# Capsule routing over 200 items: table pieces of 32 partitions by 2048 columns

### What is the reference?

```python
item_emb = lut[seq]                       # 512 x 200 rows of 128, table of 12500 rows
u = (item_emb @ s_w + s_b).reshape(b, s, K, HIDDEN).transpose(0, 2, 1, 3)   # K = 4
capsule_b = zeros((b, K, s))
for _ in range(3):
    capsule_b = where(m == 0, -10000.0, capsule_b)
    c = softmax(capsule_b, axis=1)
    v = squash(einsum('bks,bksd->bkd', c, u))
    capsule_b = capsule_b + einsum('bksd,bkd->bks', u, v)
w = softmax(einsum('bd,bkd->bk', lut[seq[:, -1]], v), axis=-1)
final = einsum('bk,bkd->bd', w, v)
score = final @ emb_table.T               # 512 x 12500
```

### What does the change do?

A chunk is loaded in four pieces as before, of the same bytes and into the same places. Piece k was all 128 partitions of the k-th quarter of the chunk's columns (512 columns, 2 KB in one run). It is now partitions 32k to 32k + 31 of all of the chunk's columns (2048 columns, 8 KB in one run). The two smaller kinds of chunk (400 and 165 columns for each capsule slot) are cut likewise. The waits ahead of each piece, the issuing engine and the semaphores are the same.

```diff
+        def columns_of(j):
+
+            at, size = chunk(j)
+            return slice(K * at, K * (at + size))
+
+        def rows_of(k):
+
+            return slice(k * P // K, (k + 1) * P // K)
...
                     sp.wait_ge(rows_landed[ahead % (ROWS_UNDER_WAY + 1)], 16 * (ahead // (ROWS_UNDER_WAY + 1) + 1))
-                    sp.dma_start(tableT_sb[:, items_of(j, k)], tableT[:, items_of(j, k)]).then_inc(chunk_landed[j], 16)
+                    sp.dma_start(tableT_sb[rows_of(k), columns_of(j)], tableT[rows_of(k), columns_of(j)]).then_inc(chunk_landed[j], 16)
```

### Where does the old version spend its time?

The page is one execution under the profiler, slowest core; times in us unless marked ns, Lnnn a source line. Parts: engine busy times, 40 slices in busy tenths (PEclk is TensorE's granted clock), DMA queues, the critical chain, the costliest instruction groups (busy, mean ns, idle before and its releaser), DMA issues.

```text
span 125.3 us, 2376 instructions; the slowest of 8 cores (96.9 to 125.3 us)
## 1 busy us (share of the span) xinstructions
PE 70.4 (56%) x874; PEld 45.0 (36%) x874; DVE 46.6 (37%) x181; ACT 27.4 (22%) x88; POOL 36.8 (29%) x39
## 2 busy tenths in 40 slices
PE   0029980100043000207697889989599799989920
PEld 0015760000032000104475767576496393523300
DVE  2874010000050000005505595679876558141410
ACT  4231210100100000101024121321523242486220
POOL 6648786867667834730000000000000000000000
PEclk9999999555555555555555555799855555999998
DMA  0601277988874655777100000000000000426581
GB/s 16 186 31 37 46 192 155 236 193 188 180 178 121 133 152 150 234 176 155 24 0 0 5 0 0 5 3 0 0 8 5 0 0 5 158 90 237 215 318 32
DMA packets 7556, 12.09 MB, mean 97 GB/s; under 512 B 1377, under 2 KB 2913, under 8 KB 7538
## 3 DMA queue, kind: packets, MB, share of 16 engines
q1 hardware_dynamic: 5616, 8.78, 25.4%
q0 software_dynamic: 1056, 1.57, 6.9%
q10 hardware_dynamic: 866, 1.52, 3.5%
HBM read 9.23 MB, written 3.20 MB: 99 GB/s over the span
## 4 chain that ended last, share of the span: by engine, by line
PE 33%; another core or an unknown queue 30%; DVE 15%; issue 8%; DMA 4%; ACT 3%; POOL 3%; DVEq 0%; ACTq 0%; POOLq 0%
PE logits_ps L922 8%; PE sums_bank L922 8%; PE capsules_bank L922 7%; PE turned L922 6%; PE turned L1003 3%; DVE exact L736 3%; DMA exact<-in_table,index 2%; DVE exact L742 2%; DMA seq<-in_seq 1%; POOL exact L515 1%; DVE partsT L753 1%; PE sums_bank L1041 1%; DVE proj_rest L762 1%; POOL newest L512 1%
## 5 line engine op out<-in xcount | busy, mean ns | idle before, releaser
L521 POOL DMA_INDIRECT exact<-in_table,index x32 | 31.9, 996 | 15.6 <-issue 13.3
L1003 PE MATMUL turned<-ident,exact 128*128 128x128 bf16 x96 | 10.3, 275 | 18.2 <-ACT partsT L577 12.3
L1003 PEld LDWEIGHTS turned<-ident,exact 128*128 128x128 bf16 x96 | 8.0, 124 | 20.7 <-issue 20.0
L922 PE MATMUL logits_ps<-exact,ident 128*128 128x512 bf16 (+1 forms) x8 | 4.2, 523 | 18.7 <-DVE exact L742 11.9
L742 DVE TENSOR_TENSOR exact<-exact,logits_ps 128x512 f32<-128x512 f32 (+1 forms) x8 | 5.0, 619 | 23.4 <-remote 18.9
L753 DVE COPY partsT<-turned 128x384 f32<-128x384 f32 x8 | 4.4, 553 | 19.9 <-remote 18.6
L577 ACT COPY partsT<-turned 128x384 f32<-128x384 f32 x8 | 3.8, 478 | 31.1 <-remote 23.8
L922 PE MATMUL turned<-tableT_sb,final 128*32 128x512 f32 (+2 forms) x88 | 10.4, 594 | 0.0
L922 PEld LDWEIGHTS logits_ps<-exact,ident 128*128 128x128 bf16 x8 | 1.0, 126 | 20.1 <-issue 18.4
L736 DVE TENSOR_TENSOR exact<-exact 128x512 f32<-128x512 f32 (+1 forms) x10 | 5.8, 580 | 3.6 <-DMA exact<-in_table,index 3.4
L922 PEld LDWEIGHTS sums_bank<-coef_parts,exact 128*128 128x128 bf16 x192 | 5.6, 103 | 2.0 <-DVE coef_parts L817 1.7
(11 more groups left out here) (132 smaller groups left out, 110.3 us busy)
## 6 DMA issues: line engine op xcount, KB each, us to landing
tableT_sb<-in_tableT SPq DMA_DIRECT2D x20, 256.0 KB
scores<-outst SPq DMA_DIRECT2D x7, 256.0 KB, 2.1
tableT_sb<-in_tableT SPq DMA_DIRECT2D x4, 200.0 KB
scores<-outst ACTq DMA_DIRECT2D x3, 256.0 KB, 2.7
exact<-in_table,index POOLq DMA_INDIRECT x32
scores<-outst SPq DMA_DIRECT2D x2, 200.0 KB, 2.1
tableT_sb<-in_tableT SPq DMA_DIRECT2D x4, 82.5 KB, 2.7
params<-in_params ACTq DMA_DIRECT2D x1, 322.0 KB
```

Source lines behind the costliest of these rows:

```text
L521: gather = nc.gpsimd.indirect_dma_start(out=exact[:, n, 0, :], out_offset=None, in_=table, in_offset=bass.IndirectOffsetOnAxis(ap=index[:, ...
L922: return nc.tensor.matmul(out_, lhsT, rhs, start=start, stop=stop, skip_group_check=True)
L1003: last = nc.tensor.transpose(dst[:, j * P:(j + 1) * P], part(g * TILES + pair * PAIR + j // X_PARTS, j % X_PARTS), ident16[:, :])
```

### How fast was the old version?

| what | value |
|---|---|
| median of 3 runs | 126.83 us (126.15 to 126.84) |
| the profiled execution's own time | 126.88 us |
| its span, core 3 | 125.3 us |
| spans of cores 0, 1, 2, 3 | 119.7, 124.7, 120.7, 125.3 us |
| spans of cores 4, 5, 6, 7 | 98.4, 96.9, 97.6, 98.1 us |
| TensorE, VectorE, ScalarE, GpSimd busy | 56%, 37%, 22%, 29% of the span |
| DMA queue 1 (SyncE) | 5616 packets, 8.78 MB, 25.4% of 16 engines |
| DMA queue 0 (GpSimd) | 1056 packets, 1.57 MB, 6.9% of 16 engines |
| first start of a product with the table | 104.2 us |

### What was predicted before the run?

The prediction took the table-load stretch on the slow die, paced by gathers, to bound the kernel. An earlier load end takes 2.5 us off 126.8, giving 124.3 us, with a range of 99 to 134 us.

### What happened to the run time?

The kernel now needs 6.6% less time.

The change made the kernel faster: the ratio to the kernel before is 0.934, with a 95% interval of 0.930 to 0.939. That is 6.6%, or about 8.3 us of 126.8. The changed kernel's times scatter more, from 118.6 to 127.9 us around a median of 124.6 (before: 126.2 to 127.1, median 126.8), so by the medians the gain is only 2.3 us; the ratio compares the least disturbed runs, the profiled one among them (118.6 us).

The account below looks back on a forecast made before the run.

Parts of the forecast that it names:

- the bound: On core 3, the table-load stretch bounds the kernel: VectorE idles 18.9 and 18.6 us, ScalarE 23.8 us, with inputs there.
- what presses on the engines: During the table load on the slow die: how long and how hard that load presses is what counts.
- fewer packets: Queue 1, table load: 2688 fewer packets at 91 ns each may free part of the DMA engines' time.
- the gathers: They pace the table load; the last starts 5.3 us later than undisturbed, and 2 to 3 us come back.
- The strongest way to the other side: Table load: 8 KB runs to 32 partitions delay gathers another 5 us and more, about 133 us; slower by over 1%: 0.32.
- The term of the sum: End of the table load: 2.5 us earlier, and the kernel's end follows, 126.8 - 2.5 = 124.3 us.
- The stretch after the load: The rest of the kernel after table pieces are issued, from 57.5 us to 125.3 us: 67.8 us.

### Why was the prediction right in its direction and wrong in its size and its path?

**The main cause of the outcome.** On one die, GpSimd's dense indirect gathers (1.00 us each, mostly 0.27 us apart) hold up the other engines, by single waits of 10 to 20 us. Pieces written to 32 neighbouring partitions relieve this: the slowest core goes from 125.3 us to 117.0 in the profiled runs. That the narrow band brings the gain, and not the longer runs, is shown: 123.9 us with 2 KB runs in the band, 128.4 with 8 KB runs on every fourth partition, 127.3 before. That the gathers make the hold-up is shown too: with the gathers left out and plain loads in their place the kernel took 96.9 us against 128.3, with no long die. How the one acts on the other is argued. The likely path is that the band makes gathers land later and so spreads them out. With the band kept and two more gathers allowed under way, the gain was gone: 128.3 us against 128.3, on a chip on which the change itself was not run. With the old wide pieces and gathers spread to one in 2.28 us, no wait ended with "remote" on any of the eight cores, though the time stayed at 126.9 us since the last gather then starts near 80 us.

What the band does not do is free the engines pause by pause. The seven profiles with a long die hold, on its cores and between 12 us and the last gather, 134 waits of over 3 us of VectorE and ScalarE that end with "remote" or "issue". Of these, 22 end in a pause of over 0.4 us of the same core's GpSimd; by the share of the time that such pauses take up, chance alone would give 21.

GpSimd's idle time ahead of its gathers orders the slowest cores of the profiled runs only roughly:

| kernel | pieces | idle before gathers | span of the slowest core |
|---|---|---|---|
| two more gathers under way | narrow, 8 KB | 14.6 us | 126.1 us |
| every fourth partition | wide, 8 KB | 15.0 us | 126.6 us |
| before | wide, 2 KB | 15.6 us | 125.3 us |
| table behind the gathers | wide, 2 KB | 13.9 us | 124.6 us |
| the change, run again | narrow, 8 KB | 15.9 us | 121.8 us |
| the change | narrow, 8 KB | 18.0 us | 117.0 us |
| narrow band, 2 KB runs | narrow, 2 KB | 18.2 us | 114.9 us |

The kernel with the table behind the gathers has the least idle time and is not the slowest, so the sum does not decide. GpSimd's waits for a gather to land are a part of it: 0.6 us on the slowest core before, 6.5 us after the change, 0.9 us when the change was run again, which gained less (121.8 us). Why the changed kernel's times scatter from 118.6 to 127.9 us is not shown.

**Right in the main: the bound.** The prediction said that the stretch of the table load bounds the kernel on the long die, by waits that end with "remote" although the inputs are there, and that the other die shows what is possible without them (core 5, 96.9 us). In the run without indirect gathers the cores took 90.5 to 94.8 us. The inputs were not there all the time, though: of VectorE's 18.9 us the product that it needed came only at 24.40 us, which leaves 10.5 us without a reason, and of ScalarE's 18.2 us 12.3 us were left after TensorE's products were done at 38.17. Only VectorE's 18.6 us were idle with the input ready nearly from the start.

**Wrong: what presses on the engines.** It said "what counts is how long and how hard the table load presses". With the whole table load moved behind the gathers the waits stayed, up to 20.7 us long, at a DMA share of 0.14; the kernel took 126.5 us against 127.3. What presses on the engines is the gathers.

**Wrong: fewer packets.** It took 2 to 3 us from 2688 fewer packets. With 8 KB runs on every fourth partition, so with the same fewer packets, the kernel took 128.4 us against 127.3 before, no gain; with 2 KB runs in the narrow band it took 123.9, the changed kernel's gain. The packets of queue 1 took 509 us with 2 KB runs and 0.240 x 16 x 126.6 = 486 us with 8 KB runs on spread partitions, so there is a saving, but the kernel's time does not follow it; in the narrow band they took 550 us. (The prediction's 256 KB per piece hold for 20 of the 28 pieces; the others have 200 and 82.5 KB.)

The Trainium skill, "SBUF — State Buffer", section "Door 1: The DMA port swizzle", says that partitions 0 to 31 reach only 8 of SBUF's 16 DMA ports. By that rule a narrow piece should move more slowly and a piece on every fourth partition should not; the traces agree, with 550 (544 when run again) against 486 us of packet time for 8 KB runs, and 0.310 x 16 x 114.9 = 570 against 509 us for 2 KB runs.

**Wrong sign: the gathers.** The prediction had the gathers end 2 to 3 us earlier and the end follow. They ended 2.3 us later on the slowest core (55.92 against 53.64 us), and later on the short die too (the last at 54.5 to 59.7 us instead of 51.3 to 53.9), where it cost what one would think: 96.9 to 98.4 us became 100.1 to 103.4. The strongest way to the other side was worked out from just this slip, "the gathers slip by another 5 us and more", with 133 us. The slip was real, but smaller, and on the long die the gain came with it. So the direction was right by luck: the path on which the prediction forecast a gain, earlier gathers, ran the other way.

**The size.** The term of the sum was -2.5 us for an earlier load; the measured change is -8.3 us (6.6%), by another mechanism. That the medians differ by 2.3 us, close to the 2.5 of the forecast, is chance too: the changed kernel's times lie between 118.6 and 127.9 us. The stretch after the load, which the sum kept at 67.8 us, was not fixed either: the load of the changed kernel's slowest core was issued by 55.7 us, and 117.0 - 55.7 = 61.3 us were left, since more of the work had been done beside the gathers.

### What carries over to other kernels?

When engines idle with their inputs ready on one die and not on the other, look at what GpSimd issues in that stretch. Timelines set beside each other give a suspicion only: here two waits that ended in a pause of GpSimd looked like proof, and a count of all waits showed nothing but chance. A run that leaves GpSimd's gathers out names the cause. A gain that comes with a slower DMA should be taken apart before it is kept; here fewer or other gathers would act on the cause, and the shape of the table pieces acts on it only by a side effect. Test each half of a change by itself: here the run length was worth nothing, and the partition band carried the gain.

### What did the runs show of the hardware?

- GpSimd's indirect gathers hold up TensorE, VectorE and ScalarE on one die at a time, by waits of up to 20.7 us, at only 35 GB/s of DMA traffic; the same gathers on the other die do no such thing. The profile puts the end of these waits down to "remote" or "issue". Which die it is did not depend on the kernel: cores 4 to 7 in all 30 runs on one chip, cores 0 to 3 in all 13 runs on another that had a long die, with wide pieces and with narrow ones on both. Why one die, and by which path, stays open.
- Small products of TensorE are held up within a list too: one to four every three quarters of a microsecond in the changed kernel, where twelve take 0.50 us otherwise. With the table behind the gathers, on core 4, they ran one at a time, 1.4 to 2.8 us apart for most of the list.
- GpSimd's own pauses do not release the others: VectorE, with its input done at 38.17 us, stayed idle to 56.38 us through three pauses of 1.2 to 1.3 us.
- The Trainium skill, "SBUF — State Buffer", section "Who interferes with whom", describes a port pair that VectorE and GpSimd share and lock, and says that TensorE and ScalarE never wait on anyone there. The waits here reach ScalarE (25.5 us in three waits on the slowest core after the change) and TensorE, and spare the other die, so that lock does not account for them.
- On the long die the even cores suffer less than the odd ones in the profiled runs, as 119.7 and 120.7 us against 124.7 and 125.3 before, 105.5 and 105.8 against 117.0 and 114.6 after.
